# DLRM tower on one core: z tiles of eight quads, the last 32 z rows on diagonal quads, tables on 128 partitions

**Trace summary.** How to read it: one execution, slowest core, us unless ns; L and a number is a source line. 1 busy time by engine, 2 the same in 40 slices (tenths; PEclk the granted TensorE clock), 3 DMA queues, 4 the chain that set the end, 5 groups by cost and what they waited for, 6 DMA issues and landing times.

```text
span 673.6 us, 12059 instructions
## 1 busy us (share of the span) xinstructions
PE 641.3 (95%) x5256; PEld 198.6 (29%) x5256; DVE 545.6 (81%) x539; ACT 73.0 (11%) x114; POOL 455.7 (68%) x472
## 2 busy tenths in 40 slices
PE   8688989999999999999999999999999999999998
PEld 5222323222222223322223333322223333223233
DVE  4799997878888999879977979887885677777771
ACT  4300101001001101100011101101011101001002
POOL 7777777777777777777777777777777777740000
PEclk9799999999999999999999999999999999999999
DMA  4646212010000020200121000000000000000000
GB/s 117 175 113 195 58 24 46 13 15 14 15 14 17 15 43 14 45 14 14 15 43 16 15 15 13 14 14 15 14 14 16 15 14 15 13 11 0 1 1 0
DMA packets 18692, 20.74 MB, mean 31 GB/s; under 512 B 8303, under 2 KB 16175, under 8 KB 18384
## 3 DMA queue, kind: packets, MB, share of 16 engines
q0 software_dynamic: 14848, 7.63, 8.4%
q1 hardware_dynamic: 3646, 12.07, 5.5%
q10 hardware_dynamic: 146, 0.27, 0.1%
HBM read 19.89 MB, written 0.05 MB: 30 GB/s over the span
## 4 chain that ended last, share of the span: by engine, by line
PE 50%; DVE 3%; issue 0%; ACT 0%
PE u_ps L858 15%; PE z_ps L870 14%; PE shared_ps L773 11%; DVE prod L734 3%; PE shared_ps L830 2%; PE shared_ps L797 2%; PE u_ps L852 2%; PE shared_ps L807 1%; PE u_ps L912 1%; PE u_ps L773 1%; DVE onehot L702 0%; PE shared_ps L780 0%; ACT h_sb L667 0%; ACT y_sb L671 0%
## 5 line engine op out<-in xcount | busy, mean ns | idle before, releaser
L734 DVE TENSOR_TENSOR prod<-u_ps,e_t 128x1024 f32<-128x1024 f32 x400 | 470.5, 1218 | 102.0 <-PE u_ps L858 71.0
L573 POOL DMA_INDIRECT rows<-tbl,ids_sb x464 | 454.8, 980 | 142.3 <-issue 140.8
L858 PE MATMUL u_ps<-e_t,w_sb 32*128 32x512 f32 x1440 | 205.3, 639 | 21.2 <-DVE prod L734 16.9
L870 PE MATMUL z_ps<-prod,ones 128*32 128x512 f32 x1600 | 197.7, 600 | 0.0
L773 PE MATMUL shared_ps<-z_t,w_sb 128*128 128x512 f32 x210 | 103.6, 617 | 0.0
L858 PEld LDWEIGHTS u_ps<-e_t,w_sb 32*128 32x128 f32 x1440 | 56.6, 182 | 142.8 <-DVE prod L734 95.6
L870 PEld LDWEIGHTS z_ps<-prod,ones 128*32 128x32 f32 x1600 | 39.7, 108 | 142.2 <-DVE prod L734 82.1
L797 PE MATMUL shared_ps<-onehot,tab 125*32 125x512 bf16 x1074 | 70.1, 395 | 4.3 <-DVE onehot L702 3.7
L702 DVE TENSOR_SCALAR onehot<-idh,row_no 125x2048 bf16<-125x2048 f16 (+2 forms) x118 | 70.7, 634 | 0.8 <-PE shared_ps L797 0.8
L773 PEld LDWEIGHTS shared_ps<-z_t,w_sb 128*128 128x128 f32 x210 | 35.8, 189 | 65.3 <-issue 53.9
L797 PEld LDWEIGHTS shared_ps<-onehot,tab 125*32 125x32 bf16 x1074 | 27.9, 99 | 53.8 <-issue 22.2
(11 more groups left out here) (41 smaller groups left out, 79.8 us busy)
## 6 DMA issues: line engine op xcount, KB each, us to landing
rows<-tbl,ids_sb POOLq DMA_INDIRECT x464
idh<-ids_half SPq DMA_DIRECT2D x9, 500.0 KB
w_sb<-w SPq DMA_DIRECT2D x1, 1792.0 KB, 14.1
w_sb<-w_int SPq DMA_DIRECT2D x1, 1152.0 KB, 13.5
w_sb<-w_int SPq DMA_DIRECT2D x1, 896.0 KB, 11.7
w_sb<-w_int SPq DMA_DIRECT2D x1, 640.0 KB, 8.9
z_t<-hot_tables SPq DMA_DIRECT2D x1, 531.2 KB
w_sb<-w SPq DMA_DIRECT2D x1, 512.0 KB, 14.0
```

The lines of the kernel that those rows point to most:

```text
L573: pool.indirect_dma_start(out=rows[:, slot, t * FPC + f, :], out_offset=None, in_=tables[ORDER[FPC * c + f]], in_offset=bass.IndirectOffse ...
L734: dve.tensor_tensor(prod[:, n % PROD_SLOTS, 2 * half:2 * half + 2, :], u_ps[:, bank:bank + 2, :], e_i, ALU.mult).then_inc(s_prod, 1)
L858: mm = pe.matmul(u_ps[:, half_banks(n, r), :], w_sb[E * r:E * r + E, q * P:(q + 1) * P], e_t[E * r:E * r + E, e_slot(g, QUADS[q][0]), :], ...
L870: mm = pe.matmul(z_ps[E * unit:E * unit + E, :], ones[:, E - FPC - FPC * pos:2 * E - FPC - FPC * pos], prod[:, n % PROD_SLOTS, unit, :], s ...
```

**Starting point.**

| what | value |
|---|---|
| median of 3 runs | 674.04 us (672.28 to 674.81) |
| the profiled execution, own time | 675.39 us |
| its span in the trace | 673.6 us |
| TensorE matmuls (PE) busy | 641.3 us, 95% |
| VectorE (DVE) busy | 545.6 us, 81% |
| GpSimd (POOL) busy | 455.7 us, 68% |
| ScalarE (ACT) busy | 73.0 us, 11% |
| TensorE's share of the chain of work that ended last | 50%, of which layer 1 (L773) 11% |
| L773, layer 1, 210 matmul records | 103.6 us, mean 617 ns |
| L734, the products on VectorE, 400 | 470.5 us, mean 1218 ns |

**Computes.**

```python
e = jnp.stack([tbl_0[ids[:, 0]], ..., tbl_39[ids[:, 39]]], axis=1)   # 2048 x 40 x 32
vi = e[:, _I_IDX, :]                                                 # the 780 pairs i < j
vj = e[:, _J_IDX, :]
z = jnp.einsum('bke,kef,bkf->bk', vi, W, vj)                         # 2048 x 780
h = jnp.concatenate([z, dense_ctx], axis=1)                          # 2048 x 796
h = jnp.maximum(h @ W_top1 + b_top1, 0.0)                            # 796 -> 512
h = jnp.maximum(h @ W_top2 + b_top2, 0.0)                            # 512 -> 256
y = h @ W_top3                                                       # 256 -> 1
```

**Patch.** The quads are put in another order, so that every z tile but the last has eight quads. The last tile has two, 32 rows in all, eight in each quarter of the partitions. For eight of the sixteen pairs of group and output block (m = 0, 1, 2 of groups 0 and 1, m = 0, 1 of group 2), the layer-1 step of this tile is left out of `SIDE`. Instead its 32 rows are copied by 16 small DMAs onto four partition quarters (`spread_rest`), and four matmuls of 32x32 tiles do that part of layer 1 inside a diagonal quad of the next group, in the places r = s, whose own matmuls (a field with itself, weights zero) are skipped there. The dense inputs no longer have rows of their own in tile 0; they take the unused rows r = s of the diagonal quads, by eight DMAs for each group instead of one. The hot tables, their one-hot rows and the spread ids are moved on 128 partitions instead of 125, padded with zeros, and a wait of SyncE's queue for the first table is gone. `SIDE` is laid out anew, and one more early step of layer 1 is left for the time after the quads in two blocks. The diff, cut (group 2's new layout stands for the four):

```diff
-QUADS = [(c, c_i) for c in range(CHUNKS) for c_i in list(range(c)) + [c] * (c % 2)]
+DIAGONAL_AT = {1: 1, 3: 1, 5: 3, 7: 3, 9: 9}
+QUADS = []
+for _c in range(CHUNKS):
+    _partners = list(range(_c))
+    if _c in DIAGONAL_AT:
+        _partners.insert(DIAGONAL_AT[_c], _c)
+    QUADS += [(_c, _c_i) for _c_i in _partners]
...
-FIRST_TILE = 3
-DENSE_ROW = 16
+TILE_QUADS = 8
...
-    return 0 if q < FIRST_TILE else 1 + (q - FIRST_TILE) // 8
+    return q // TILE_QUADS
...
+DENSE_RUNS = [(z_tile(q), E * unit_of(q, s, s) + FPC * z_pos(q) + s)
+              for q in range(TILE_STARTS[-1]) if is_diagonal(q) for s in range(0, FPC, 2)]
+DENSE_TILES = sorted({t for t, _ in DENSE_RUNS})
+assert 2 * len(DENSE_RUNS) == DENSE
+
+REST = E // FPC
+REST_TILE = Z_TILES - 1
+assert FPC * (N_QUADS - TILE_STARTS[REST_TILE]) == REST
...
-EARLY_TILES = {0: [3, 4, 4, 5], LAST: [4, 5, 5, 6]}
+EARLY_TILES = {0: [3, 3, 4, 5], LAST: [4, 4, 5, 5]}
...
+RESTS = {}
+for _g in range(1, GROUPS):
+    for _m, _q in enumerate([q for q in range(N_QUADS) if is_diagonal(q)][1:4 if _g < LAST else 3]):
+        RESTS[_g * N_QUADS + _q] = (_g - 1, _m)
+
+
+def layer1_tiles(g, m):
+
+    return Z_TILES - ((g, m) in RESTS.values())
+
+
 def layer1_steps(g, m):
 
-    return [("layer1", g, m, t) for t in range(early_tiles(g, m), Z_TILES)]
+    return [("layer1", g, m, t) for t in range(early_tiles(g, m), layer1_tiles(g, m))]
...
-    return (g * Z_TILES + t) % Z_SLOTS
+    return REST_SLOT if t == REST_TILE else (g * REST_TILE + t) % REST_SLOT
...
+place(2, 0, 1, turn(2, 2))
+place_pairs(2, 1, 2, layer1_steps(1, 0))
+place(2, 5, 1, turn(2, 4))
+place_pairs(2, 3, 2, hot_chunk(3, 0))
+place(2, 9, 1, turn(2, 5))
+place_pairs(2, 5, 3, layer1_steps(1, 1))
+place(2, 15, 1, turn(2, 6))
+place_pairs(2, 8, 3, hot_chunk(3, 1))
+place(2, 21, 1, turn(2, 7))
+place_pairs(2, 11, 3, layer1_steps(1, 2))
+place(2, 29, 1, turn(2, 8))
+place_pairs(2, 15, 4, layer1_steps(1, 3))
+place(2, 37, 1, turn(2, 9))
+place_pairs(2, 19, 2, layer2_steps(1, 0))
+place_pairs(2, 21, 2, layer2_steps(1, 1))
+place_pairs(2, 23, 1, [("layer3", 1)])
...
-    return (n - 1) % N_QUADS in TILE_ENDS or sum(step[0] != "turn" for step in SIDE[n]) < 2
+    return (n - 1) % N_QUADS in TILE_ENDS or all(step[0] == "turn" for step in SIDE[n])
...
+                first, last = table_at(c, 0) * E, table_at(c + 1, 0) * E
+                sp.dma_start(z_flat[:, stage_at + first:stage_at + last], hot_tables[:, first:last]).then_inc(
                     s_tab[c], 16)
...
-            def dense(g):
-
-                sp.wait_ge(s_z_out, g * Z_TILES + 1)
-                sp.dma_start(z_t[DENSE_ROW:DENSE_ROW + DENSE, z_slot(g, 0), :],
-                             dense_t[:, g * B:(g + 1) * B]).then_inc(s_dense, 16)
+            def dense(g, t):
+                sp.wait_ge(s_z_out, g * Z_TILES + t + 1)
+                for i, (tile, row) in enumerate(DENSE_RUNS):
+                    if tile == t:
+                        sp.dma_start(z_t[row:row + 2, z_slot(g, t), :],
+                                     dense_t[2 * i:2 * i + 2, g * B:(g + 1) * B]).then_inc(s_dense[t], 16)
+
+            def spread_rest(g):
+                sp.wait_ge(s_z_out, (g + 1) * Z_TILES)
+                if g >= 1:
+
+                    sp.wait_ge(s_filled, max(use("layer1", g - 1, m) for n, (_, m) in RESTS.items() if n // N_QUADS == g) + 1)
+                for r in range(FPC):
+                    for u in range(FPC):
+                        sp.dma_start(z_t[E * r + REST * u:E * r + REST * u + REST, SPREAD_SLOT, :],
+                                     z_t[E * u:E * u + REST, REST_SLOT, :]).then_inc(s_rest, 16)
...
-            sp.wait_ge(s_tab[0], 2 * 16)
...
-                dense(g)
-                for h in range(IDH_SLOTS, len(HOT_LIST)):
-                    if HOT_LIST[h - IDH_SLOTS][0] == g + 1:
-                        spread_ids(h)
+                dense(g, DENSE_TILES[0])
+                spreads = [h for h in range(IDH_SLOTS, len(HOT_LIST)) if HOT_LIST[h - IDH_SLOTS][0] == g + 1]
+                for h in spreads[:2]:
+                    spread_ids(h)
+                for t in DENSE_TILES[1:]:
+                    dense(g, t)
+                for h in spreads[2:]:
+                    spread_ids(h)
                 if g >= 1:
                     result(g - 1)
+                if g < LAST:
+                    spread_rest(g)
...
-            act.dma_start(z_flat[:HOT_P, stage_at:stage_at + first_half.stop], hot_tables[:, first_half]).then_inc(
+            act.dma_start(z_flat[:, stage_at:stage_at + first_half.stop], hot_tables[:, first_half]).then_inc(
...
+                if n + 1 in RESTS:
+                    layer1_out(*RESTS[n + 1])
...
+                full = [RESTS[n]] if n in RESTS else [step[1:3] for step in SIDE[n] if step[0] == "layer1" and step[3] == REST_TILE]
+                for g, m in full:
+                    if early_tiles(g, m) > 0:
+                        dve.wait_ge(s_filled, use("layer1", g, m) + 1)
...
-                if t == 0:
-                    pe.wait_ge(s_dense, 16 * (g + 1))
+                if t in DENSE_TILES:
+                    pe.wait_ge(s_dense[t], 16 * sum(tile == t for tile, _ in DENSE_RUNS) * (g + 1))
...
+                if n in RESTS:
+                    pe.wait_ge(s_rest, 16 * FPC * FPC * (RESTS[n][0] + 1))
+                    for r in range(FPC):
+                        m = RESTS[n][1]
+                        mm = pe.matmul(shared_ps[E * r:E * r + E, :], w1_rest_sb[E * r:E * r + E, E * m:E * m + E],
+                                       z_t[E * r:E * r + E, SPREAD_SLOT, :], start=False, stop=True)
+                    mm.then_inc(s_filled, 1)
                 if is_diagonal(q):
                     for r in range(FPC):
                         for s in range(FPC):
+                            if n in RESTS and r == s:
+                                continue
...
-            for t in range(EARLY_TILES[LAST][2], Z_TILES - 1):
-                tail_layer1(2, t)
+            for m in range(2, N_M1):
+                for t in range(EARLY_TILES[LAST][m], Z_TILES - 1):
+                    tail_layer1(m, t)
...
+    w1_rest = w1[:, REST_TILE, :].reshape(FPC, E, H1)[:, :REST].reshape(E, N_M1, FPC, E).transpose(2, 0, 1, 3).reshape(P, -1)
...
-        "hot_tables": np.concatenate([x[f"tbl_{f}"].reshape(HOT_P, -1) for f in HOT_FIELDS], axis=1),
+        "hot_tables": np.pad(np.concatenate([x[f"tbl_{f}"].reshape(HOT_P, -1) for f in HOT_FIELDS], axis=1),
+                             ((0, P - HOT_P), (0, 0))),
```

More of the change, by code:

```diff
@@ L90, in z_pos @@
     return q - TILE_STARTS[z_tile(q)]
-assert FPC * FIRST_TILE <= DENSE_ROW
+DENSE_RUNS = [(z_tile(q), E * unit_of(q, s, s) + FPC * z_pos(q) + s)
[5 more added lines that the diff above has]
+assert FPC * (N_QUADS - TILE_STARTS[REST_TILE]) == REST
 SLOTS = 3
@@ L99 @@
 Z_SLOTS = 14
+REST_SLOT, SPREAD_SLOT = 12, 13
 OH_SLOTS = 6
@@ L177, with rest_quad @@
 LAST = GROUPS - 1
-EARLY_TILES = {0: [3, 4, 4, 5], LAST: [4, 5, 5, 6]}
+EARLY_TILES = {0: [3, 3, 4, 5], LAST: [4, 4, 5, 5]}
 def early_tiles(g, m):
     return EARLY_TILES[g][m] if g in EARLY_TILES else 0
+RESTS = {}
[4 more added lines that the diff above has]
+    return Z_TILES - ((g, m) in RESTS.values())
 def layer1_steps(g, m):
-    return [("layer1", g, m, t) for t in range(early_tiles(g, m), Z_TILES)]
+    return [("layer1", g, m, t) for t in range(early_tiles(g, m), layer1_tiles(g, m))]
+def rest_quad(g, m):
+    return next(n for n in RESTS if RESTS[n] == (g, m))
 def early_steps(g, m):
@@ L248 @@
 place(0, 31, 1, turn(0, 8))
-place_pairs(0, 16, 3, early_steps(0, 2))
+place_pairs(0, 17, 2, early_steps(0, 2))
 place(0, 39, 1, turn(0, 9))
-place_pairs(0, 20, 5, early_steps(0, 3))
+place_pairs(0, 20, 3, early_steps(0, 3))
 place(1, 0, 1, turn(1, 2))
@@ L255 @@
 place(1, 5, 1, turn(1, 4))
-place_pairs(1, 3, 2, layer1_steps(0, 1))
-place(1, 9, 1, turn(1, 5))
-place_pairs(1, 5, 3, layer1_steps(0, 2))
+place_pairs(1, 3, 3, hot_chunk(2, 0))
+place(1, 11, 1, turn(1, 5))
+place_pairs(1, 6, 2, layer1_steps(0, 1))
 place(1, 15, 1, turn(1, 6))
-place_pairs(1, 8, 3, hot_chunk(2, 0))
+place_pairs(1, 8, 3, hot_chunk(2, 1))
 place(1, 21, 1, turn(1, 7))
-place_pairs(1, 11, 3, hot_chunk(2, 1))
-place_pairs(1, 14, 1, layer1_steps(0, 3))
+place_pairs(1, 12, 1, layer1_steps(0, 2))
@@ L264 @@
 place(1, 29, 1, turn(1, 8))
[L265 to L268, removed]
-place_pairs(1, 20, 5, hot_chunk(2, 2))
[L271 to L310, removed]
@@ new lines @@
+place_pairs(1, 15, 1, layer1_steps(0, 3))
+place_pairs(1, 16, 2, layer2_steps(0, 0))
+place_pairs(1, 18, 2, layer2_steps(0, 1))
+place(1, 38, 1, turn(1, 9))
+place(1, 39, 1, [("layer3", 0)])
+place_pairs(1, 20, 5, hot_chunk(2, 2))
+place(2, 0, 1, turn(2, 2))
[6 more added lines that the diff above has]
+place_pairs(2, 8, 3, hot_chunk(3, 1))
@@ new lines @@
+place(2, 21, 1, turn(2, 7))
[6 more added lines that the diff above has]
+place_pairs(2, 23, 1, [("layer3", 1)])
```

(61 more changed lines are left out.)

**After the run.** New time over old: 1.0142, so slower.

The changed kernel took 683.48 us (median of 5 runs, 682.02 to 687.09) against 674.04 us before. The ratio is 1.0142, 95% interval 1.0122 to 1.0162. The profiled execution of the changed kernel was the longest of its five, 687.09 us with a span of 685.3 us; the other four had spans of 680.2 to 682.8 us.

What follows compares the result with a forecast made beforehand. The prediction took TensorE to bound the last two groups, with waits for tables at the start. From 674 us it took off 6 us for removed steps and 4 us for the start: 664 us, 80% range 658 to 670.

Steps and rivals of the forecast that it cites:

- TensorE sets the pace, so every step that goes away shortens the kernel.: Last two groups: TensorE busy 158.7 of 160 us; removing eight layer-1 steps, 0.86 to 0.99 us each, gives 6 us.
- The 32x32 matmuls cost nothing in the diagonal quad.: Diagonal quads: the 32x32 matmuls stand where useless ones stood, so such a quad stays at 1.14 us.
- The copies of the last tile may come late.: Before diagonal quads: 16 small DMAs 5 us late in three groups, plus VectorE waits, give 680 us; slower 0.04.
- The tables on 128 partitions, without a wait of the queue, arrive earlier.: Start: both tables arrive earlier, so TensorE's 3.15 us gap closes; 4 us taken for the start.
- The gathers run ahead of their turns, so the start gives 4 us.: Start: gathers run ahead of their turns and should not give back the 4 us from faster tables.
- The tail keeps the same number of steps.: Tail of the kernel: its number of steps stays the same; no time gained or lost was given.

Runs made afterwards that it cites:

- the start alone: The kernel before with only hot tables and spread ids moved on 128 partitions and SyncE's wait for the first table gone: 672.76 us, ratio 0.9979.
- the old rule for the sums: The changed kernel, with a quad's sum ahead of the side work where fewer than two steps stand there, not only where none does: 682.78 us.

**Why the prediction was wrong.**

I forecast 664 us (658 to 670), from 6 us for eight removed steps of layer 1 and 4 us for a start with faster tables. It became 683.5 us. The measured steps from one kernel to the other (the kernel before took 674.05 us beside four of these runs and 674.24 us beside the other, so the differences of 1 to 2 us are less sure than the others):

| step | median us | difference |
|---|---|---|
| before | 674.05 | |
| with the start alone | 672.76 | -1.3 |
| and the new order of quads, dense inputs and side work, tiles ending at even places | 674.64 | +1.9 |
| and tiles ending at odd places | 681.00 | +6.4 |
| and eight steps of layer 1 replaced by 32x32 matmuls, VectorE adding first | 676.27 | -4.7 |
| and VectorE adding after its products: the change | 683.48 | +7.2 |

**The main cause is two places in the order of the work, worth 13.6 us together, and neither is an amount of work.** The first: z tiles now end between the pairs of quads in which TensorE is scheduled, and no longer inside a pair. Where a tile has ended just ahead of a pair, the schedule takes one of the pair's two sums forward, and behind the pair's second multiplication only one sum is left: it fills 1.07 us, VectorE's half product takes about 1.2 us, and in a pair looked at TensorE waited 0.44 us. This strikes in 21 more pairs. With only the borders of the tiles moved by one quad, from odd to even places, the kernel without the 32x32 part went from 681.0 to 674.6 us, and with only the borders moved the other way the kernel before went from 674.2 to 681.2 us, and in the trace the pairs concerned took 6.9 us longer. The second: for the first group's output blocks, VectorE has to add the early part of layer 1 before the shared PSUM bank is free. Its products and a one-hot of the same quad went first, and the turn that needed the bank waited. With the addition alone moved ahead of them the time fell from 683.5 to 676.3 us.

**"TensorE sets the pace, so every step that goes away shortens the kernel."** Nearly right for the steps, and false for the kernel. With VectorE adding first, the eight steps gave 4.7 us, where the forecast had 6; TensorE's busy time fell by 6.5 us for them. The step that failed is taking a share of busy time, TensorE's 158.7 of 160 us, as proof that the order was free. TensorE was that full with this order: with the tile borders alone moved by one quad, it waited for VectorE's products 40 times instead of 34. The quads got another order and new tile borders, and the forecast put this at nothing without a reason. It cost 6.4 us for the borders and 1.9 us for the rest.

**"The 32x32 matmuls cost nothing in the diagonal quad."** Right for TensorE's own time: a diagonal quad with them took 1.15 us, without them 1.14. Wrong for the kernel: they leave their result in the shared bank, and the forecast had no term for the time until VectorE empties it. This is the second step that failed, at 7.2 us.

**"The copies of the last tile may come late."** This was my way to a slower time, 680 us, at 5 us in each of three groups. In the changed kernel's trace TensorE waited once, 1.4 us, for the first copies. What made the kernel slower was the bank behind the 32x32 part: two turns waited 2.5 and 2.6 us for it. With the second the clock that TensorE was granted fell to its 1.2 GHz level for almost 7 us. With the addition first, both waits and this stretch are gone. The clock's part is an estimate from the trace: a mean granted clock of 0.52 over 7 us takes at most 3.4 us (0.48 of 7), so waits and clock come to at most 8.5 us, of which 7.2 were measured. That the forecast's slow way ended near the measured time is luck: it is another wait.

**"The tables on 128 partitions, without a wait of the queue, arrive earlier."** Right: the first came 3.7 us sooner (VectorE starts on it at 5.00 us, before at 8.72), and the DMA share of the first ten microseconds rose from 0.26 to 0.75. No run parts the 128 partitions from the dropped wait. The Trainium skill's page "DMA: Bandwidth & Descriptors" states in its section "Why a DMA increments its semaphore by 16 and not by 1" that a transfer is split over the largest number of engines, up to 16, that divides the slowest dimension of both its source and its destination; by that rule 125 partitions use 5 and 128 use 16. The shares agree with it: 0.26 is below 5 of 16 engines (0.31), and 0.75 needs more than 5.

**"The gathers run ahead of their turns, so the start gives 4 us."** This step failed too. With the start alone put into the kernel before, it gave 1.3 us. The first gathered chunk needs sixteen indirect DMAs, which GpSimd issues one after the other, from 3.0 to 24.2 us in that run's trace, about 1.3 us each. The first turn began 5.0 us later, at 29.2 us, after a wait of 4.29 us for the rows. No turn had waited for rows before, but only because the tables were later still: the first multiplication came 7.2 us sooner, the first turn 2.8 us. In the changed kernel three later turns, up to 111 us, waited for their rows as well, 0.2 us each, and GpSimd's gathers hold 12% of the chain that ended last.

**"The tail keeps the same number of steps."** Wrong, though small: two steps of layer 1 moved from the side work of the last group behind its last quad, ten instead of eight. From the start of the last product to the end of the span it took 21.4 us instead of 20.5.

What stays open: the 1.9 us between the start alone and the whole new order with even ends were not divided further. Two of four runs of the kernel before with odd ends had spans 3.9 us longer than the traced one, at a granted clock of 0.992 against 0.997, and there is no trace of them. One wait of 2.76 us in the changed kernel's trace, which the profile puts down to no other engine, was not there in the traces with VectorE adding first, with the old rule for the sums, or without the eight steps. That execution was 3.6 us above the median of its five, so the median may well be without this wait.

**What to carry to other kernels.**

When an engine is 99% busy in a pipeline of two engines, as TensorE was here, its order is part of the tuning. Before moving a boundary (a tile's end, a bank's use), check what each gap behind a dependent instruction will hold afterwards, and whether a rule of the schedule strikes at odd places that never struck at even ones. When a shared bank is emptied by another engine, put the emptying ahead of that engine's long work, not behind it. A faster start is worth only what the next source allows: look at the first item of each queue, not at the queue's average.

**What the runs showed of the hardware.**

- An idle stretch of TensorE of 2.60 us went over into almost 7 us at the 1.2 GHz level in the changed kernel (granted clock 0.52 from 242 to 249 us). A stretch of 2.49 us, 34 us earlier in the same trace, did not; the multiplication behind it took 1.14 us. With the old rule for the sums the same two waits were 3.20 and 2.96 us: the multiplication behind the first took 2.09 us, the one behind the second 1.14. So a wait of this size costs twice in one place and once in another.
- Four 32x32 matmuls that accumulate into one PSUM bank and twelve that write others run side by side in 1.15 us, as the sixteen did before in 1.14.
- GpSimd issued the indirect DMAs of a gather one every 1.3 us: sixteen took from 3.0 to 24.2 us.
